# First layer's scan: who copies the destinations, and when rows and marks are prepared

## The chip, the cores and the metric

The kernel runs on one core of one Trainium2 chip. The metric is the device time of one execution in microseconds. The kernel before takes 7915.01 us, the median of 3 runs (7914.08 to 7915.79). All engines are named as in the profile: PE is the matrix engine, DVE the vector engine, ACT the scalar engine, POOL the GpSimd engine, SP the engine that issues loads.

## What is computed

The reference is a graph network of two layers over 6250 nodes with 64 features and 206,250 edges. The change lies in the first of the two, after its edges have been sorted by source node:

```python
h = jnp.maximum(_layernorm(x, axis=-1), 0.0)
# layer 0
head_rel = jnp.concatenate([h[src], relation_emb[edge_type]], axis=-1)
att_scores = jax.nn.sigmoid(head_rel @ att_w + att_b)
aggr_emb = jax.ops.segment_sum(att_scores * h[dst], src, num_segments=6250)
x = x + jnp.tanh(aggr_emb @ W_w.T + W_b)
h = jnp.maximum(_layernorm(x, axis=-1), 0.0)
# layer 1: segment softmax and weighted sum over the same edges
x = x + _L1_gnn_ref(h, edge_index, edge_attr_32, ...)
```

The segment sum runs over edges in the order of their source node. It is computed as a scan: a running sum that is multiplied by 1 where an edge has the same source as the edge ahead of it, and by 0 where a new source begins.

## The kernel before, in words

The kernel has six parts, one after the other, with a barrier of all engines between them: a setup, a histogram of the sources, a counting sort, the first layer's edges, the first layer's nodes, the second layer's edges and then its nodes. The sort writes one record of 100 floats for each edge into main memory, in order of the source: 32 edge attributes, the destination (`DST`), the source (`SRC`), the gate (`GATE`, the sigmoid above), and from `H0` on the 64 features of the destination node.

The change lies in `relation_layer`, the part for the first layer's edges. The sorted stream is cut into 128 runs, one for each partition, and each partition's run into 62 chunks of T = 26 edges. A chunk of records is 128 x 26 x 100 floats, 1300 KB. The chunks are worked in pairs (`loop`: the first and the last pair are written out, the pairs between are a loop on the chip), and `b`, the chunk's number modulo 2, picks the buffer. For each chunk n:

- SP loads the records into `rec[b]` (L753). Ahead of that it waits on `s_add` until the product of chunk n-2, the last reader of that buffer, is done.
- DVE copies the destinations twice, as whole numbers into `idx[b]` (L809) and into `dst_s` (L810), which the second layer reads later, and the sources into `rows` (L811). From two neighbouring columns of `rows` it makes the mark `same` (L812). These four are `prepare`.
- ACT spreads `same` over the 64 features into `keep[b]` (L778, in `mark`).
- DVE copies the carry, the last state of the chunk ahead, into the first column of `add` (L822), multiplies features and gates into `add` (L823), and scans `keep` and `add` into `state[b]` (L829). These three are `scan`.
- ACT transposes the state into `packed[b]` (L790) and issues the store of 832 KB to `sums` (L792).

There are two ways through the part, chosen on the chip by a flag (`either`): one in which POOL gathers the destination's features by `idx`, and one in which they are taken from the record. In the profiled execution no gather of this part ran: it is the second way, `gather` being False. In that way the DVE program is, for each chunk, `prepare(n)` and then `scan(n)`; in the gathering way it is `prepare(n + 1)` and then `scan(n)`. Each engine works through its own program in order; a wait holds back all that stands behind it on its engine.

`Chain` counts the DVE instructions whose completion a later one waits for; `mark` adds one to the count, `then` adds one and waits, `wait` waits for all so far. Its `per_turn` is the number of marks in a pair of chunks.

Of the kernel before, what the change touches and what calls it, by code (L numbers as in the profile page):

```python
# [30 lines left out]
T = 26  # L31
# [9 lines left out]
DST, SRC, GATE, H0 = EC, EC + 1, EC + 2, EC + 4  # L41
# [24 lines left out]
def by_run(stream):  # L66
    return stream[0:STREAM, :].rearrange("(p t) c -> p t c", t=NT)
# [10 lines left out]
def wait(eng, s, n):  # L78

    if not isinstance(n, int) or n > 0:  # L80
        eng.wait_ge(s, n)


def loop(eng, body):


    body(0)
    with eng.Fori(1, PAIRS - 1) as i:
        body(i)
    body(PAIRS - 1)  # L90
# [54 lines left out]
def at_start(i, b=0):  # L145
    return isinstance(i, int) and i == 0 and b == 0


def at_end(i, b=1):
    return isinstance(i, int) and i == PAIRS - 1 and b == 1  # L150
# [568 lines left out]
def relation_layer(k):  # L719


    nc = k.nc
    with ExitStack() as ctx:
        tile, bank, sem = helpers(k, ctx)
        rows = tile("rows", [P, 1 + NT])
        rec = [tile(f"rec_r{b}", [P, T, REC]) for b in range(2)]
        idx = [tile(f"idx_r{b}", [P, T], I32) for b in range(2)]
        got = [tile(f"got_r{b}", [P, T, D]) for b in range(2)]

        keep = [tile(f"keep_r{b}", [P, D, T1]) for b in range(2)]  # L730
        add = tile("add_r", [P, D, T1])
        state = [tile(f"state_r{b}", [P, D, T1]) for b in range(2)]
        packed = [tile(f"packed_r{b}", [P, T, D]) for b in range(2)]
        s_zero, s_idx, s_add, s_state, s_keep, s_packed, s_dve, s_passed = (
            sem(n) for n in ("s_zero_r", "s_idx_r", "s_add_r", "s_state_r", "s_keep_r", "s_packed_r", "s_dve_r", "s_passed_r"))
        s_rec, s_got, s_store = ([sem(f"{n}{b}") for b in range(2)] for n in ("s_rec_r", "s_got_r", "s_store_r"))
        records_v, sums_v = by_run(k.records), by_run(k.sums0)

        def either(eng, body):

            flag = eng.value_load(k.slow[0:1, 0:1], min_val=0, max_val=CHUNKS)
            with eng.If(flag != 0):
                body(True)
            with eng.Else():
                body(False)

        with nc.Block() as block:
            @block.sync
            def _(sp):
                def body(i):  # L750
                    for b in range(2):
                        wait(sp, s_add, 2 * i + b - 1)
                        sp.dma_start(rec[b][:], records_v[:, bass.ds(i * 2 * T + b * T, T), :]).then_inc(s_rec[b], 16)  # L753

                loop(sp, body)

            @block.gpsimd
            def _(pool):
                def body(i):
                    for b in range(2):  # L760
                        n = 2 * i + b
                        wait(pool, s_add, n - 1)
                        pool.wait_ge(s_idx, n + 1)
                        pool.sem_inc(s_passed, 1)
                        for t in range(T):
                            nc.gpsimd.indirect_dma_start(
                                got[b][:, t, :], None, k.h_table,
                                bass.IndirectOffsetOnAxis(ap=idx[b][:, t:t + 1], axis=0)).then_inc(s_got[b], 16)

                either(pool, lambda gather: loop(pool, body) if gather else pool.sem_inc(s_passed, 1))  # L770

            @block.scalar
            def _(act):
                def mark(n, i, b):

                    act.wait_ge(s_idx, n + 1)
                    wait(act, s_state, n - 1)
                    nc.scalar.copy(keep[b][:, :, 1:T1], bc(k.same[:, bass.ds(n * T, T)], 1, D)).then_inc(s_keep, 1)  # L778

                act.wait_ge(s_zero, 4)  # L780
                mark(0, 0, 0)

                def body(i):
                    for b in range(2):
                        n = 2 * i + b
                        if not at_end(i, b):
                            mark(n + 1, i + b, 1 - b)
                        act.wait_ge(s_state, n + 1)
                        wait(act, s_store[b], 16 * i)
                        nc.scalar.copy(packed[b][:], state[b][:, :, 1:T1].rearrange("p d t -> p t d")).then_inc(s_packed, 1)  # L790
                        act.wait_ge(s_packed, n + 1)
                        act.dma_start(sums_v[:, bass.ds(n * T, T), :], packed[b][:]).then_inc(s_store[b], 16)  # L792

                loop(act, body)
                for b in range(2):
                    act.wait_ge(s_store[b], 16 * PAIRS)

            @block.vector
            def _(dve):
                c = Chain(dve, s_dve, 2 * 4)  # L800

                def prepare(n, i, b):

                    t0 = i * 2 * T + b * T
                    dve.wait_ge(s_rec[b], 16 * (i + 1))
                    if at_start(i, b):

                        c.mark(nc.vector.tensor_copy(rows[:, 0:1], rec[b][:, 0:1, SRC]))
                    c.mark(nc.vector.tensor_copy(idx[b][:], rec[b][:, :, DST]))  # L809
                    c.mark(nc.vector.tensor_copy(k.dst_s[:, bass.ds(t0, T)], rec[b][:, :, DST]))  # L810
                    c.then(nc.vector.tensor_copy(rows[:, bass.ds(t0 + 1, T)], rec[b][:, :, SRC]))  # L811
                    nc.vector.tensor_tensor(k.same[:, bass.ds(t0, T)], rows[:, bass.ds(t0 + 1, T)],  # L812
                                            rows[:, bass.ds(t0, T)], ALU.is_equal).then_inc(s_idx, 1)

                def scan(n, i, b, gather):
                    if gather:
                        dve.wait_ge(s_got[b], SCATTERED * (i + 1))
                    h_dst = got[b][:] if gather else rec[b][:, :, H0:REC]
                    if at_start(i, b):
                        c.mark(nc.vector.memset(add[:, :, 0:1], 0.0))  # L820
                    else:
                        c.mark(nc.vector.tensor_copy(add[:, :, 0:1], state[1 - b][:, :, T:T1]))  # L822
                    nc.vector.tensor_tensor(add[:, :, 1:T1], h_dst.rearrange("p t d -> p d t"),  # L823
                                            bc(rec[b][:, :, GATE], 1, D), ALU.mult).then_inc(s_add, 1)
                    c.wait()
                    dve.wait_ge(s_add, n + 1)
                    dve.wait_ge(s_keep, n + 1)
                    wait(dve, s_packed, n - 1)
                    nc.vector.tensor_tensor_scan(state[b][:].rearrange("p d t -> p (d t)"), keep[b][:].rearrange("p d t -> p (d t)"),  # L829
                                                 add[:].rearrange("p d t -> p (d t)"), 0.0, ALU.mult, ALU.add).then_inc(s_state, 1)  # L830
                    dve.wait_ge(s_state, n + 1)

                for b in range(2):
                    nc.vector.memset(keep[b][:, :, 0:1], 0.0).then_inc(s_zero, 2)

                def way(gather):
                    c.begin(0)
                    c.fewer = 0
                    if gather:
                        prepare(0, 0, 0)  # L840

                    def body(i):
                        if not at_start(i):
                            c.begin(i)
                        for b in range(2):
                            n = 2 * i + b
                            if not gather:
                                prepare(n, i, b)
                            elif not at_end(i, b):
                                prepare(n + 1, i + b, 1 - b)  # L850
                            scan(n, i, b, gather)
                        if not at_end(i):
                            c.end()

                    loop(dve, body)

                either(dve, way)
                c.wait()
                c.mark(nc.vector.tensor_copy(k.first_row[:], rows[:, 1:2]))
                c.mark(nc.vector.tensor_copy(k.last_row[:], rows[:, NT:NT + 1]))  # L860
                c.then(nc.vector.tensor_copy(k.tail0[:], state[1][:, :, T]))
# [793 lines left out]
```

## Time and profile before

| | us |
|---|---|
| median of 3 runs | 7915.01 |
| the profiled execution, its own time | 7917.51 |
| its span, first to last instruction | 7915.5 |
| DVE busy in the span | 3690.0 |
| POOL busy | 3227.8 |
| PE busy | 2900.1 |
| ACT busy | 2298.4 |

The share of the span is an average over parts with different limits, so the part that is changed is read for itself. Its first load is issued 3962.36 us from the start of the span, and its last scan ends at 4468.59. In the page's 40 slices it fills slices 21 and 22 and a part of the next: there DVE stands at 9, 6 and 2 tenths of 10, the DMA engines at 7, 7 and 4, and they move 260, 269 and 164 GB/s. PE does nothing there.

In the rows below a group of instructions is given as line, engine, operation, what it writes and reads, and count; a duration is in us where not marked ns.

### The profile page before, as it was taken

How to read it: one execution, taken by the hardware profiler on the slowest of the kernel's cores; microseconds unless marked ns; L12 is line 12 of the kernel's file. 1: busy time of each engine (PE TensorE's matmuls, PEld its weight loads, DVE VectorE, ACT ScalarE, POOL GpSimd, SP SyncE). 2: the span in 40 equal slices, each digit the busy share in tenths (PEclk: the TensorE clock that was granted, in tenths of full speed). 3: DMA queues.
4: the chain of work that ended last, by engine and by line, in shares of the span. 5: the costliest groups of instructions: out<-in, count | busy, mean ns of one | idle time of the engine just before them, and what ended most of it. 6: DMA issues, size and time to landing. Idle time of an engine off the chain costs nothing. (4 is left out here: it accounts for less than half of the span.)

```text
span 7915.5 us, 80068 instructions
## 1 busy us (share of the span) xinstructions
PE 2900.1 (37%) x26720; PEld 2273.8 (29%) x26720; DVE 3690.0 (47%) x6558; ACT 2298.4 (29%) x3161; POOL 3227.8 (41%) x3385
## 2 busy tenths in 40 slices
PE   4744444444444444444300152222223332333324
PEld 3633433433434434334200131111111111112113
DVE  7744434434444444434389624444444444444443
ACT  0111211111111111111156333444444444444432
POOL 0144344344443443443500235555544445555542
PEclk9866666666666666666655555555555555555555
DMA  3011111111111111111177422333332223333310
GB/s 45 29 52 44 47 47 43 47 47 43 49 45 42 50 46 42 50 45 41 39 260 269 164 64 76 88 89 83 83 81 81 81 81 82 89 88 83 83 57 17
DMA packets 459618, 572.08 MB, mean 72 GB/s; under 512 B 349939, under 2 KB 358003, under 8 KB 451632
## 3 DMA queue, kind: packets, MB, share of 16 engines
q1 hardware_dynamic: 309440, 265.27, 12.2%
q0 software_dynamic: 107904, 193.55, 8.5%
q10 hardware_dynamic: 42224, 112.63, 3.7%
q8 instruction: 27, 0.44, 0.0%
q14 instruction: 23, 0.19, 0.0%
HBM read 308.06 MB, written 263.14 MB: 72 GB/s over the span
## 5 line engine op out<-in xcount | busy, mean ns | idle before, releaser
L497 POOL DMA_INDIRECT records<-rec,place x1612 | 1548.7, 961 | 2406.7 <-ACTq L599 1921.1
L1133 POOL DMA_INDIRECT got_a<-kv_table,idx_a x1612 | 1525.0, 946 | 1414.7 <-DVE idx_a L1244 911.6
L685 DVE TENSOR_SCALAR dst_hot<-p_dst,number 128x512 bf16<-128x512 f32 x434 | 308.9, 712 | 1022.0 <-remote 708.6
L1148 PE MATMUL p_a<-ident,flat_attr 128*128 128x128 f32 x434 | 124.3, 434 | 1702.0 <-ACT attr_t L1189 954.4
L529 PE MATMUL p_h<-window,dst_hot 128*128 128x64 bf16 x4836 | 376.6, 216 | 975.2 <-issue 975.2
L518 PE MATMUL p_look<-parts,lo_hot_t 128*128 128x98 bf16 x4836 | 526.8, 247 | 513.4 <-DVE earlier L703 513.0
L580 ACT COPY h_dst<-p_h 128x256 f32<-128x256 f32 x434 | 155.2, 358 | 1912.6 <-remote 1120.2
L703 DVE TENSOR_TENSOR earlier<-p_same,less_b 128x512 bf16<-128x512 f32 x434 | 282.7, 651 | 910.8 <-remote 456.5
L1261 DVE TENSOR_TENSOR prod<-got_a,wide 128x1664 f32<-128x1664 f32 x62 | 117.1, 1888 | 1105.8 <-remote 1104.7
L1148 PEld LDWEIGHTS p_a<-ident,flat_attr 128*128 128x128 f32 x434 | 75.3, 214 | 1741.6 <-ACT attr_t L1189 978.6
L529 PEld LDWEIGHTS p_h<-window,dst_hot 128*128 128x128 bf16 x4836 | 277.9, 112 | 1007.9 <-issue 1007.9
L518 PEld LDWEIGHTS p_look<-parts,lo_hot_t 128*128 128x128 bf16 x4836 | 399.8, 118 | 550.8 <-DVE earlier L703 543.7
L609 ACT COPY lo_hot_t<-p_t 128x512 bf16<-128x512 bf16 x434 | 241.1, 556 | 1025.4 <-PE p_t L542 569.9
L521 PE MATMUL p_look<-hi_hot,earlier 128*128 128x49 bf16 x1612 | 401.8, 249 | 34.5 <-issue 34.5
L1286 DVE TENSOR_TENSOR add_a<-got_a,wide 128x1664 f32<-128x1664 f32 x62 | 186.2, 3004 | 464.3 <-ACT wide L1205 256.6
L1189 ACT COPY attr_t<-p_a 128x512 f32<-128x512 f32 x124 | 66.0, 533 | 1057.5 <-remote 956.4
L638 DVE TENSOR_TENSOR picked<-p_look,hi_hot 128x392 f32<-128x392 f32 x434 | 335.2, 772 | 0.0
L520 PE MATMUL p_look<-hist,lo_hot_t 128*128 128x49 bf16 x2294 | 305.8, 210 | 71.8 <-issue 71.8
L568 PE MATMUL p_place<-hi_hot,lo_hot 128*128 128x49 bf16 x1612 | 234.0, 274 | 238.9 <-DVE parts L695 221.6
L1157 PE MATMUL p_w<-b_row,ones 1*128 1x512 f32 x248 | 209.6, 941 | 280.3 <-ACT soft L1197 144.7
L1253 DVE TENSOR_TENSOR_SCAN wide<-wide,query 128x1836 f32<-128x1836 f32 x62 | 247.4, 3991 | 80.1 <-ACT wide L1179 47.8
L564 PE MATMUL p_same<-lo_hot_t 128*128 128x128 bf16 x1612 | 215.6, 257 | 166.3 <-issue 166.3
(310 smaller groups left out, 8393.3 us busy)
## 6 DMA issues: line engine op xcount, KB each, us to landing
rec_r<-records SPq DMA_DIRECT2D x62, 1300.0 KB, 6.5
sums<-packed_a ACTq DMA_DIRECT2D x62, 936.0 KB
q_starts<-zero_q SPq DMA_DIRECT2D x62, 884.0 KB
qin<-q_starts SPq DMA_DIRECT2D x62, 884.0 KB
sums<-packed_r ACTq DMA_DIRECT2D x62, 832.0 KB, 6.6
records<-rec,place POOLq DMA_INDIRECT x1612
attr_a<-records SPq DMA_DIRECT2D x62, 416.0 KB
got_a<-kv_table,idx_a POOLq DMA_INDIRECT x1612
```

The source lines that it names most:

```text
L497: nc.gpsimd.indirect_dma_start(k.records, bass.IndirectOffsetOnAxis(ap=place[b][:, t:t + 1], axis=0), rec[b][:, t, :], None).then_inc(s_se ...
L518: nc.tensor.matmul(both, at, k.parts[qb][:, part, :, :], start=(part == 0), stop=False)
L520: nc.tensor.matmul(to, at, hist[qb][:, e, :], start=False, stop=False)
L521: last = nc.tensor.matmul(to, earlier[qb][:, j, :], k.hi_hot[b][:, :, g * G + j], start=False, stop=True)
L529: last = nc.tensor.matmul(p_h[:, j * D:(j + 1) * D], dst_hot[qb][:, j * P:(j + 1) * P], window[b][:, part, :], start=(part == 0), stop=(pa ...
L568: last = nc.tensor.matmul(p_place[:, 0:HI], k.lo_hot[b][:, :, t], k.hi_hot[b][:, :, t], start=False, stop=True, skip_group_check=True)
L609: nc.scalar.copy(lo_hot_t[qb][:, 0:size(g) * P], p_t[:, 0:size(g) * P]).then_inc(s_t_copied, 1)
L638: nc.vector.tensor_tensor(picked[:, 0:n, :, :], p_look[gb][:, 0:n * 2 * HI].rearrange("p (g a h) -> p g a h", a=2, h=HI), bc(k.hi_hot[b][: ...
L685: nc.vector.tensor_scalar(dst_hot[qb][:, 0:m * P], p_dst[:, 0:m * P], k.number[:], None, ALU.is_equal).then_inc(s_dst_hot, 1)
L703: nc.vector.tensor_tensor(earlier[qb][:, 0:m, :], p_same[:, 0:m * P].rearrange("p (g e) -> p g e", e=P), bc(k.less_b[:], 1, m), ALU.mult). ...
L1133: nc.gpsimd.indirect_dma_start(got[b][:, t, :], None, k.kv_table, bass.IndirectOffsetOnAxis(ap=idx[b][:, t:t + 1], axis=0)).then_inc(s_got ...
L1253: nc.vector.tensor_tensor_scan(flat, flat, query[b][:].rearrange("p c t -> p (c t)"), 0.0, ALU.mult, ALU.add).then_inc(s_q, 1)
```

## The change

In the way without gathering, DVE no longer copies the destinations: `idx` is written only where POOL gathers, and `dst_s` is written by ACT, in `mark`, ahead of the spreading of `same`. ACT waits there for the chunk's records itself. A new semaphore `s_dst` counts ACT's copies; SP waits for it beside `s_add` ahead of a load, since ACT now reads the buffer too, and so does POOL in the other way. And the way without gathering takes the order of the other: `prepare(0)`, and then for each chunk `prepare(n + 1)` and `scan(n)`. The marks in a pair are 4 now, or 6 with gathering, where there were 8; one wait of the chain behind the loop is gone.

```diff
--- before.py
+++ after.py
@@ -731,8 +731,8 @@
         add = tile("add_r", [P, D, T1])
         state = [tile(f"state_r{b}", [P, D, T1]) for b in range(2)]
         packed = [tile(f"packed_r{b}", [P, T, D]) for b in range(2)]
-        s_zero, s_idx, s_add, s_state, s_keep, s_packed, s_dve, s_passed = (
-            sem(n) for n in ("s_zero_r", "s_idx_r", "s_add_r", "s_state_r", "s_keep_r", "s_packed_r", "s_dve_r", "s_passed_r"))
+        s_zero, s_idx, s_add, s_state, s_keep, s_packed, s_dve, s_passed, s_dst = (
+            sem(n) for n in ("s_zero_r", "s_idx_r", "s_add_r", "s_state_r", "s_keep_r", "s_packed_r", "s_dve_r", "s_passed_r", "s_dst_r"))
         s_rec, s_got, s_store = ([sem(f"{n}{b}") for b in range(2)] for n in ("s_rec_r", "s_got_r", "s_store_r"))
         records_v, sums_v = by_run(k.records), by_run(k.sums0)
 
@@ -750,6 +750,7 @@
                 def body(i):
                     for b in range(2):
                         wait(sp, s_add, 2 * i + b - 1)
+                        wait(sp, s_dst, 2 * i + b - 1)
                         sp.dma_start(rec[b][:], records_v[:, bass.ds(i * 2 * T + b * T, T), :]).then_inc(s_rec[b], 16)
 
                 loop(sp, body)
@@ -761,6 +762,7 @@
                         n = 2 * i + b
                         wait(pool, s_add, n - 1)
                         pool.wait_ge(s_idx, n + 1)
+                        pool.wait_ge(s_dst, n + 1)
                         pool.sem_inc(s_passed, 1)
                         for t in range(T):
                             nc.gpsimd.indirect_dma_start(
@@ -773,6 +775,8 @@
             def _(act):
                 def mark(n, i, b):
 
+                    act.wait_ge(s_rec[b], 16 * (i + 1))
+                    nc.scalar.copy(k.dst_s[:, bass.ds(n * T, T)], rec[b][:, :, DST]).then_inc(s_dst, 1)
                     act.wait_ge(s_idx, n + 1)
                     wait(act, s_state, n - 1)
                     nc.scalar.copy(keep[b][:, :, 1:T1], bc(k.same[:, bass.ds(n * T, T)], 1, D)).then_inc(s_keep, 1)
@@ -797,17 +801,17 @@
 
             @block.vector
             def _(dve):
-                c = Chain(dve, s_dve, 2 * 4)
-
-                def prepare(n, i, b):
+                c = Chain(dve, s_dve)
+
+                def prepare(n, i, b, gather):
 
                     t0 = i * 2 * T + b * T
                     dve.wait_ge(s_rec[b], 16 * (i + 1))
                     if at_start(i, b):
 
                         c.mark(nc.vector.tensor_copy(rows[:, 0:1], rec[b][:, 0:1, SRC]))
-                    c.mark(nc.vector.tensor_copy(idx[b][:], rec[b][:, :, DST]))
-                    c.mark(nc.vector.tensor_copy(k.dst_s[:, bass.ds(t0, T)], rec[b][:, :, DST]))
+                    if gather:
+                        c.mark(nc.vector.tensor_copy(idx[b][:], rec[b][:, :, DST]))
                     c.then(nc.vector.tensor_copy(rows[:, bass.ds(t0 + 1, T)], rec[b][:, :, SRC]))
                     nc.vector.tensor_tensor(k.same[:, bass.ds(t0, T)], rows[:, bass.ds(t0 + 1, T)],
                                             rows[:, bass.ds(t0, T)], ALU.is_equal).then_inc(s_idx, 1)
@@ -834,20 +838,18 @@
                     nc.vector.memset(keep[b][:, :, 0:1], 0.0).then_inc(s_zero, 2)
 
                 def way(gather):
+                    c.per_turn = 2 * (3 if gather else 2)
                     c.begin(0)
                     c.fewer = 0
-                    if gather:
-                        prepare(0, 0, 0)
+                    prepare(0, 0, 0, gather)
 
                     def body(i):
                         if not at_start(i):
                             c.begin(i)
                         for b in range(2):
                             n = 2 * i + b
-                            if not gather:
-                                prepare(n, i, b)
-                            elif not at_end(i, b):
-                                prepare(n + 1, i + b, 1 - b)
+                            if not at_end(i, b):
+                                prepare(n + 1, i + b, 1 - b, gather)
                             scan(n, i, b, gather)
                         if not at_end(i):
                             c.end()
@@ -855,7 +857,6 @@
                     loop(dve, body)
 
                 either(dve, way)
-                c.wait()
                 c.mark(nc.vector.tensor_copy(k.first_row[:], rows[:, 1:2]))
                 c.mark(nc.vector.tensor_copy(k.last_row[:], rows[:, NT:NT + 1]))
                 c.then(nc.vector.tensor_copy(k.tail0[:], state[1][:, :, T]))
```

The way without gathering, on DVE before, at the first two chunks (the number behind a buffer's name is `b`):

```order
L811 COPY rows<-rec_r0 128x26
L812 TENSOR_TENSOR same<-rows 128x26 [waits s_dve_r]
L820 MEMSET add_r 128x64
L823 TENSOR_TENSOR add_r<-rec_r0 128x64x26
L829 SCALAR_TENSOR_TENSOR state_r0<-keep_r0,add_r 128x1728 [waits s_keep_r,s_add_r,s_dve_r]
L809 CAST idx_r1<-rec_r1 128x26 [waits s_rec_r1,s_state_r]
L810 CAST dst_s<-rec_r1 128x26
L811 COPY rows<-rec_r1 128x26
L812 TENSOR_TENSOR same<-rows 128x26 [waits s_dve_r]
L822 COPY add_r<-state_r0 128x64
L823 TENSOR_TENSOR add_r<-rec_r1 128x64x26
L829 SCALAR_TENSOR_TENSOR state_r1<-keep_r1,add_r 128x1728 [waits s_keep_r,s_add_r,s_dve_r]
```

The same place on DVE now:

```order
L815 COPY rows<-rec_r0 128x26
L816 TENSOR_TENSOR same<-rows 128x26 [waits s_dve_r]
L815 COPY rows<-rec_r1 128x26 [waits s_rec_r1]
L816 TENSOR_TENSOR same<-rows 128x26 [waits s_dve_r]
L824 MEMSET add_r 128x64
L827 TENSOR_TENSOR add_r<-rec_r0 128x64x26
L833 SCALAR_TENSOR_TENSOR state_r0<-keep_r0,add_r 128x1728 [waits s_keep_r,s_add_r,s_dve_r]
L815 COPY rows<-rec_r0 128x26 [waits s_rec_r0,s_state_r]
L816 TENSOR_TENSOR same<-rows 128x26 [waits s_dve_r]
L826 COPY add_r<-state_r0 128x64
L827 TENSOR_TENSOR add_r<-rec_r1 128x64x26
L833 SCALAR_TENSOR_TENSOR state_r1<-keep_r1,add_r 128x1728 [waits s_keep_r,s_add_r,s_dve_r]
```

The wait for `s_rec` of a chunk's records stood behind the scan of the chunk ahead of it; now it stands one whole `scan` earlier, ahead of the carry, product and scan of the chunk ahead. Both copies of the destinations are gone from DVE.

The same way on SP before, the loop and what is ahead of it:

```order
L753 DMA rec_r0<-records 128x2600
L753 DMA rec_r1<-records 128x2600
L88 UNCONDITIONAL_BRANCH
L88 ISA
L753 ISA [waits s_add_r]
L753 DMA rec_r0<-records 128x2600
L753 ISA [waits s_add_r]
L753 DMA rec_r1<-records 128x2600
```

And on SP now:

```order
L754 DMA rec_r0<-records 128x2600
L754 DMA rec_r1<-records 128x2600
L88 UNCONDITIONAL_BRANCH
L88 ISA
L754 ISA [waits s_dst_r,s_add_r]
L754 DMA rec_r0<-records 128x2600
L754 ISA [waits s_dst_r,s_add_r]
L754 DMA rec_r1<-records 128x2600
```

The loads stand where they stood, behind the product of the chunk two ahead; the wait for ACT's copy has joined it.

## Rows read from the trace of the kernel before

**Rows 1.** Stretches (length; busy by engine; PE clock, DMA share, GB/s): the first layer's edges.

```profile
3962.00:4476.00 514.00, 0.00 (x0) 0.00 (x0) 471.56 (x440) 307.63 (x124) 0.00 (x0) 0.50 0.77 263
```

**Rows 2.** Groups by line (busy us, mean ns | idle before), 3950 to 4470 us.

```profile
L829 DVE TENSOR_TENSOR_SCAN state_r<-keep_r,add_r 128x1728 f32<-128x1728 f32 x62 | 233.0, 3758 | 4.9
L790 ACT COPY packed_r<-state_r 128x1664 f32<-128x1664 f32 x62 | 215.3, 3472 | 2.1 <-DVE state_r L829 2.1
L823 DVE TENSOR_TENSOR add_r<-rec_r 128x1664 f32<-128x1664 f32 x62 | 196.1, 3162 | 0.0
L778 ACT COPY keep_r<-same 128x1664 f32 (+1 forms) x62 | 98.1, 1583 | 237.9 <-DVE same L812 237.9
```

**Rows 3.** Timeline (start, duration, engine, line, [idle before]), one chunk from 4202 us.

```profile
4202.13 0.18 DVE L809 CAST idx_r<-rec_r 128x26 int32<-128x26 f32 x1
4202.26 0.18 DVE L810 CAST dst_s<-rec_r 128x26 f32 x1
4202.40 0.18 DVE L811 COPY rows<-rec_r 128x26 f32 x1
...
4202.95 3.16 DVE L823 TENSOR_TENSOR add_r<-rec_r 128x1664 f32<-128x1664 f32 x1
...
4204.60 3.45 ACT L790 COPY packed_r<-state_r 128x1664 f32<-128x1664 f32 x1
4206.15 3.76 DVE L829 TENSOR_TENSOR_SCAN state_r<-keep_r,add_r 128x1728 f32<-128x1728 f32 x1
4206.28 8.65 SPq L753 DMA_DIRECT2D rec_r<-records  x2
4208.21 0.34 ACTq L792 DMA_DIRECT2D sums<-packed_r  x1
4210.44 0.18 DVE L809 CAST idx_r<-rec_r 128x26 int32<-128x26 f32 x1 [0.53 <-DVE state_r L829]
```

**Rows 4.** Waits of SP (us in total, times, longest), 4000 to 4450 us.

```profile
SPq L753 <- DVE add_r L823: 417.1, 56, 7.7
```

**Rows 5.** One line, L753, its loads from issue to landing.

```profile
DMA to landing us min/median/max: 5.4/6.5/8.6
```

**Rows 6.** Timeline of SP, issues of the first three loads.

```profile
3962.36 0.34 SPq L753 DMA_DIRECT2D rec_r<-records  x1
...
3962.76 0.43 SPq L753 DMA_DIRECT2D rec_r<-records  x1
...
3971.94 0.34 SPq L753 DMA_DIRECT2D rec_r<-records  x1
```

**Rows 7.** DMA issues (KB each, us to landing), the same three loads, one stretch each.

```profile
rec_r<-records SPq DMA_DIRECT2D x1, 1300.0 KB, 5.7
...
rec_r<-records SPq DMA_DIRECT2D x1, 1300.0 KB, 8.6
...
rec_r<-records SPq DMA_DIRECT2D x1, 1300.0 KB, 5.4
```

**Rows 8.** Timeline of DVE at the first chunk.

```profile
3968.07 0.15 DVE L808 COPY rows<-rec_r 128x1 f32<-128x1 f32 x1 [5.33 <-DMA rec_r<-records]
...
3968.32 0.17 DVE L811 COPY rows<-rec_r 128x26 f32<-128x26 f32 x1
...
3968.71 3.06 DVE L823 TENSOR_TENSOR add_r<-rec_r 128x1664 f32<-128x1664 f32 x1
```

**Rows 9.** Timeline, the last scan of the part.

```profile
4464.83 3.76 DVE L829 TENSOR_TENSOR_SCAN state_r<-keep_r,add_r 128x1728 f32<-128x1728 f32 x1
```

**Rows 10.** DMA issues, the last store but one, issued at 4466.54 us.

```profile
sums<-packed_r ACTq DMA_DIRECT2D x1, 832.0 KB, 3.4
```

**Rows 11.** Stretches: around the third load alone, and one chunk.

```profile
3971.80:3979.30 7.50, 0.00 (x0) 0.00 (x0) 7.37 (x7) 3.03 (x2) 0.00 (x0) 0.50 0.50 178
4200.00:4208.10 8.10, 0.00 (x0) 0.00 (x0) 7.89 (x8) 5.04 (x3) 0.00 (x0) 0.50 0.80 272
```

## The prediction

> **What bounds the kernel now.** The change touches only the part for the first layer's edges, so I read that part alone, in five views. First the table by stretches [rows 1]: of 514.0 us DVE is busy 471.6, ACT 307.6, and PE and POOL not at all, while the DMA engines are 77% busy. DVE is the bound, DMA is second. Then the groups by line [rows 2]: for each of 62 chunks DVE spends 3758 ns on the scan and 3162 ns on the product, 6.92 us of a chunk; ACT spends 3.47 and 1.58 us, and waits 237.9 us in all for the mark. Then the timeline of one chunk [rows 3]: 8.31 us from one copy to the next, of which 0.53 is idle; that idle comes at every second chunk, so it is the turn of the loop. Over the whole part a chunk takes (4464.83 + 3.76 - 3968.07) / 62 = 8.07 us [rows 8, 9].
>
> The fourth view is the one that decides here: when records arrive. SP waits for the product of the chunk two ahead, 417.1 us in 56 waits [rows 4]: each load is issued as soon as its buffer is free, and never earlier. It starts 0.17 us after the product ends (4202.95 + 3.16 = 4206.11, load at 4206.28 [rows 3]; 3968.71 + 3.06 = 3971.77, load at 3971.94 [rows 6, 8]) and lands 5.4 to 8.6 us later, 6.5 in the median [rows 5]. Now its first reader is DVE's copy of chunk n+2, which stands behind scan n, product n+1 and scan n+1, some 3.8 + 8.1 = 11.9 us behind the product that freed the buffer. So nobody waits for a load but the first [rows 8].
>
> **The change part by part.**
>
> *Two copies leave DVE.* From copy to copy it is 0.13 and 0.14 us in the loop [rows 3]; 62 x 0.27 = 16.7 us less DVE time, if DVE stays the bound. The wait taken out behind the loop is a single one, worth some tenths of a us: nothing.
>
> *One copy joins ACT.* No row shows ACT copying 128x26. It cannot be below nothing, since it adds an instruction; above it is bounded by ACT's copy of 128x1664, 1.58 us [rows 2]. It is as small as DVE's 0.18 us copies [rows 3], so I take 0.2. Either way ACT has 3.47 + 1.58 + 0.34 for the issue + at most 1.58 = 7.0 us to do in a chunk, under any period below. It costs nothing on the path.
>
> *SP waits for that copy too.* ACT makes the copy of chunk n ahead of the packing of chunk n-1, and SP needs it only for the load of chunk n+2, after product n. ACT reaches it at the latest when its store of chunk n-2 is issued, about 7.9 us after product n-2; SP asks two periods after that product, over 16 us. Nothing. If this cover went, every load would be late by what is missing.
>
> *Rows and marks are prepared a chunk ahead.* This is the term. DVE's order is now: scan n-1, wait for the records of chunk n+1, rows and mark of n+1, carry, product n, scan n. But the load of chunk n+1 is issued only when product n-1 is done, and between them DVE has only scan n-1, 3.76 us. The load needs 5.4 or more. So the wait that nobody had becomes one for each chunk, with carry, product and scan queued behind it although their own data has long been there; and since the next load waits for that product, it closes into a circle through DVE, SP and the DMA:
>
> - product n-1 ends, SP issues: 0.17 us [rows 3];
> - the load lands: L;
> - DVE goes on: 0.01 us at the first load (3962.36 + 5.7 = 3968.06 against 3968.07 [rows 6 to 8]), plus one register instruction that now stands behind the wait, about 0.04 (0.13 from copy to copy in the loop against 0.25 / 3 = 0.08 in the code written out [rows 3, 8]): 0.05;
> - from the copy of the rows to the product: 4202.95 - 4202.40 = 0.55 [rows 3];
> - the product: 3.16 [rows 3].
>
> The period is L + 3.93 us. The scan lies inside the load.
>
> *What L is.* The nearest row is the third load: alone on the DMA engines, the first two having landed by 3962.76 + 8.6 = 3971.36 and it starting at 3971.94; it takes 5.4 us [rows 6, 7]. In the steady state before, loads take 6.5 [rows 5] since a store starts 1.9 us into each (4208.21 against 4206.28 [rows 3]). In the new circle the store comes at another place: packing starts when the scan ends, 3.8 us after the product, takes 3.45, and the store starts 0.16 after it (4204.60 + 3.45 = 4208.05 to 4208.21 [rows 3]): 7.4 us after the product, when the load (landed at 0.17 + 5.4 = 5.6) is done. Alone a store takes 3.4 us [rows 10], until 10.8; the next load starts at about 9.5. Of some 5 us in which load and store lie together now, 1.3 remain. The present overlap costs 6.5 - 5.4 = 1.1 us, so this one costs up to 0.3; since it is a store's tail beside a load's first us, I take 0.1. L = 5.5, the period 9.43 us.
>
> On the page "DMA: Bandwidth & Descriptors", section "Rules for kernel authors", the Trainium skill advises issuing a DMA early and waiting on its semaphore late; this change leaves the issue where it is and waits earlier. By that rule the trace agrees: 6.5 us of landing cost nothing while the wait stood 11.9 us behind the issue. The same page's "Anatomy of one DMA" section prices a transfer at about 2.0 us plus its bytes at 436 GB/s, measured on another issuing path; for 1300 KB that is an estimate of 5.05 us, by which the period would be 8.98 and the time 7971, against 5.4 in the row.
>
> *The sum.* The first product comes later too: the second load is now waited for ahead of it. 3971.36 + 0.01 + (3968.71 - 3968.32 = 0.39) + 3.06 = 3974.8, against 3971.8 before [rows 6 to 8]. Then follow 60 periods, for products 1 to 60, since loads 2 to 61 are in the circle: 60 x 9.43 = 565.8, to 4540.6. The end is as before, one scan, carry and product of the last chunk, and its scan: 3.80 + 0.16 + 3.20 + 3.76 = 10.9, to 4551.5. Before it was 4464.83 + 3.76 = 4468.6 [rows 9]. So the part takes 82.9 us more. What follows has no reason to change: same work, and PE's granted clock is already at 0.50, the lower of the two levels, all through this part [rows 1]. The profiled execution took 7917.51 us for a span of 7915.5; with 82.9 it comes to 8000.4. The median of the runs shown is 2.5 lower, so the forecast is 7998 us, 1.05% slower.
>
> **The rivals.**
>
> *A. Loads stay as slow as now.* L = 6.5: period 10.43, 60 us more, 8058. For it: that is the median of all loads, and the DMA engines are 80% busy through a chunk now [rows 11]. Against it: that share is load and store together; the third load kept the engines busy only for 0.50 x 7.5 = 3.75 us [rows 11], and the new period moves the store out of the load's way and lowers the share.
>
> *B. The records are there in time, and DVE's saving shows: faster.* The mechanism is that of the copies taken off DVE, at 0.27 us a chunk: 7915.0 - 16.7 = 7898. It decides where a load lands inside the scan, L of 3.6 us or less, and the change breaks even where 60 x (L + 3.93) equals the old 482.7 us, at L = 4.1. For it: DVE is the bound by every busy figure, and a load's data takes the engines just 3.75 us. Against it: no load of the 62 landed in under 5.4 us [rows 5].
>
> *C. Loads get faster than any seen.* With less traffic L might go to 5.0, the period to 8.93: 30 us less than forecast, 7968. Against it: the third load was alone already.
>
> *D. ACT or the new wait of SP sets the period.* It would take more than 9.4 us of ACT work in a chunk, against 5.4 plus the copy; each 0.1 us above the period costs 6 us. Nothing in the rows speaks for it.
>
> **How the numbers follow.** Forecast with L between 5.1 and 6.0: 0.78 (7974 to 8028). A, with L from 6.0 up: 0.10. C: 0.05. B, or anything that ends at or below the present time: 0.05, of which 0.03 faster by over 0.2% and 0.02 within. D: 0.02. What a measurement of this kernel can tell from no change is about 0.2%, 16 us. The range takes the forecast and the nearer parts of A and C, L of 5.05 to 6.25: 7971 to 8043. Slower is 0.78 + 0.10 + 0.05 + 0.02 = 0.95.
>
> **What would show it.** In the profile after, a new wait: DVE's copy of the rows for the DMA of the records, at about 0.17 + 5.5 + 0.05 - 3.8 = 1.9 us a time, some 115 us in 60 waits. DVE busy in the part falls by 62 x 0.36 = 22 us, while the part grows from 514 to 597 us. The landing of the loads falls from 6.5 to about 5.5 in the median, and the DMA share from 0.80 to below 0.70 in a chunk. ACT's wait for the mark grows. The prediction is wrong if DVE does not wait for the records, wrong in size if L is not 5.4 to 5.6, and wrong in its parts if ACT's copy takes over 0.4 us or SP is seen waiting for it.

## The result, and the profile after

The changed kernel takes 8015.49 us (median of 6 runs, 8013.79 to 8019.73), the kernel before 7914.55 in the runs beside it (6 runs, 7909.68 to 7915.79). The ratio is 1.0129, with a 95% interval of 1.0116 to 1.0142: slower by 101 us, where 83 had been forecast. The time lies inside the range, 17.5 us above the single forecast.

First the place. The profiled execution took 8016.51 us, 99.0 more than that of before. From the landing of the first records to the end of the last scan it was 4468.59 - 3968.07 = 500.5 us [rows 8, 9]. The rows that answer to these in the timeline of the changed kernel (start, duration, engine, line, operation, what ended the idle time):

```profile
3959.43 32.05 SPq L754 DMA_DIRECT2D rec_r<-records  x5
...
3965.24 0.15 DVE L812 COPY rows<-rec_r 128x1 f32<-128x1 f32 x1 [5.43 <-DMA rec_r<-records]
...
3968.49 0.18 DVE L815 COPY rows<-rec_r 128x26 f32<-128x26 f32 x1 [2.79 <-DMA rec_r<-records]
...
3968.89 3.05 DVE L827 TENSOR_TENSOR add_r<-rec_r 128x1664 f32<-128x1664 f32 x1
...
4552.03 3.14 DVE L827 TENSOR_TENSOR add_r<-rec_r 128x1664 f32<-128x1664 f32 x1
...
4562.45 3.76 DVE L833 TENSOR_TENSOR_SCAN state_r<-keep_r,add_r 128x1728 f32<-128x1728 f32 x1
```

Now it is 4566.21 - 3965.24 = 601.0 us. These 100.5 us are the whole loss; all else together is 1.5 us shorter. The second load is waited for ahead of the first product, as forecast: the product ends 12.5 us after the first load's issue, where it was 9.4 [rows 6, 8]. From there to the end of product 60, at 4555.17, it takes 583.2 us, 9.72 for each of 60 chunks.

Where the time went within a chunk shows in the groups by line (busy us, mean ns | idle time ahead of it and what ended it), beside [rows 2]:

```profile
L833 DVE TENSOR_TENSOR_SCAN state_r<-keep_r,add_r 128x1728 f32<-128x1728 f32 x62 | 233.0, 3758 | 4.9
L794 ACT COPY packed_r<-state_r 128x1664 f32<-128x1664 f32 x62 | 214.3, 3456 | 227.1 <-DVE state_r L833 227.1
L827 DVE TENSOR_TENSOR add_r<-rec_r 128x1664 f32<-128x1664 f32 x62 | 194.3, 3134 | 0.0
L782 ACT COPY keep_r<-same 128x1664 f32 (+1 forms) x62 | 98.1, 1582 | 0.4 <-DVE same L816 0.4
L779 ACT CAST dst_s<-rec_r 128x26 f32 (+1 forms) x62 | 14.7, 237 | 94.8 <-ACT packed_r L794 49.7 <-DMA rec_r<-records 45.0
...
L815 DVE COPY rows<-rec_r 128x26 f32 (+1 forms) x62 | 11.4, 184 | 133.5 <-DMA rec_r<-records 133.5
```

No instruction became slower. New is the last row: 133.5 us in which DVE waits for records, beside 5.4 us for the first load; before, it waited for the first load alone, 5.3 us [rows 8]. ACT's new copy takes 237 ns in the mean, and nobody waits for it. SP still waits for the product alone, as in [rows 4] (us in all, times, longest):

```profile
SPq L754 <- DVE add_r L827: 513.4, 57, 9.4
```

One turn of the circle, in the timeline of the changed kernel (to hold beside [rows 3]):

```profile
4202.16 3.14 DVE L827 TENSOR_TENSOR add_r<-rec_r 128x1664 f32<-128x1664 f32 x1
...
4205.42 3.76 DVE L833 TENSOR_TENSOR_SCAN state_r<-keep_r,add_r 128x1728 f32<-128x1728 f32 x1
4205.47 9.91 SPq L754 DMA_DIRECT2D rec_r<-records  x2
4209.29 3.48 ACT L794 COPY packed_r<-state_r 128x1664 f32<-128x1664 f32 x1 [3.80 <-DVE state_r L833]
4211.17 0.18 DVE L815 COPY rows<-rec_r 128x26 f32 x1 [1.99 <-DMA rec_r<-records]
...
4211.74 3.15 DVE L827 TENSOR_TENSOR add_r<-rec_r 128x1664 f32<-128x1664 f32 x1
4212.93 0.34 ACTq L796 DMA_DIRECT2D sums<-packed_r  x1
```

The product ends at 4205.30; the load is issued 0.17 us later; the scan is over at 4209.18; DVE then stands 1.99 us until the records are there, and the next product starts 0.57 us behind that. The store is issued at 4212.93, when this load has landed and the next is not yet issued (4214.89 + 0.17). Load and store mostly part, and both land sooner than before, where a store took 6.6 us in the median. The landings of the loads (L754), and below them those of the stores (L796), min/median/max:

```profile
DMA to landing us min/median/max: 5.4/5.7/8.7
...
DMA to landing us min/median/max: 3.4/3.4/4.5
```

Loads fell from 6.5 [rows 5] to 5.7 us; yet the kernel is slower, since of DVE's work only the scan, 3.76 us, still runs beside each load, and the rest of the load is waited for.

### The profile page after: what moved, and what is told of

Read it like the earlier page. It is cut to its first block and busy times, and to the rows that moved or that the text cites. A ratio compares the mean times of both kernels' runs of the same rounds, so it can differ in the third digit from the quotient of the medians.

```text
span 8014.6 us, 80123 instructions
## 1 busy us (share of the span) xinstructions
PE 2904.0 (36%) x26720; PEld 2271.2 (28%) x26720; DVE 3671.0 (46%) x6434; ACT 2316.7 (29%) x3223; POOL 3228.8 (40%) x3385
## 3 DMA queue, kind: packets, MB, share of 16 engines
q1 hardware_dynamic: 309440, 265.27, 11.7%
## 5 line engine op out<-in xcount | busy, mean ns | idle before, releaser
L794 ACT COPY packed_r<-state_r 128x1664 f32<-128x1664 f32 x62 | 214.3, 3456 | 227.1 <-DVE state_r L833 227.1
```

## The experiments

The theory: the new place of DVE's wait closes a circle (product, load, rows and mark, product), whose period is the landing of the load plus some 4 us; the move of the copies has no part in the loss. The rivals: ACT's copy with the waits on it costs the time; or preparing rows and marks ahead costs by itself, wherever its wait stands.

The experiments lie on three chips, on which the kernel before takes different times: 7909.62 us beside the first four experiments, 7869.54 beside the loads of 20 edges and the first small store, 7872.43 beside the last four (beside the first result it was 7914.55). Differences are therefore taken against it on the same chip, and between experiments in the profile of this part alone, from the start of the first scan to that of the last, 61 chunks. That stretch is 4464.83 - 3971.86 = 493.0 us before, and 4562.45 - 3972.03 = 590.4 in the changed kernel; a second profile of the changed kernel, on another chip, gave 588.5.

**Rows and marks in their own chunk again.** ACT's copy and SP's wait stay.

```diff
-                    prepare(0, 0, 0, gather)
+                    if gather:
+                        prepare(0, 0, 0, gather)
...
-                            if not at_end(i, b):
+                            if not gather:
+                                prepare(n, i, b, gather)
+                            elif not at_end(i, b):
                                 prepare(n + 1, i + b, 1 - b, gather)
```

> The changed kernel with one part undone: without gathering, DVE prepares rows and marks in their own chunk again; ACT keeps the copy of the destinations and SP its new wait. Theory (the wait for the records, 1.9 to 2.8 us a chunk, is all of the loss): DVE waits for no load but the first, two copies of 0.13 and 0.14 us a chunk are gone, a chunk takes 8.07 - 0.27 = 7.80 us, so 7914.6 - 16.7 = 7898 us. Rival (ACT's copy ahead of the mark, or SP's wait for it, is what costs): about 8015 us, as the changed kernel. Second rival (the copies on DVE were hidden in its gaps): 7915 us.

Measured: 7897.49 us, ratio 0.9983 (0.9974 to 0.9992): not only the loss is gone, the kernel is 12 us faster than before. The stretch is 482.4 us. The row of the copy, in the groups by line, and the landing of the loads:

```profile
L815 DVE COPY rows<-rec_r 128x26 f32 (+1 forms) x62 | 11.3, 183 | 20.4 <-DVE state_r L833 16.1
...
DMA to landing us min/median/max: 5.4/6.6/8.4
```

DVE waits for no load in the loop, with loads that land later (6.6) than in the changed kernel (5.7). SP does wait for ACT's copy here, 131.2 us in 58 waits, but then for the product too, which ends at least 3.2 us after that copy; each load is still issued within 0.18 us of the product's end. So ACT's copy and SP's wait cost nothing that shows, and the whole loss is in the order on DVE. The saving is smaller than worked out, 10.6 us of the stretch instead of 16.7; the reason is below.

**Rows and marks a chunk ahead, but behind the product.** `ahead` is `prepare(n + 1)`; it now stands between the product and the scan of chunk n.

```diff
+                    if ahead:
+                        ahead()
                     c.wait()
                     dve.wait_ge(s_add, n + 1)
```

> The changed kernel with rows and marks still prepared a chunk ahead, but behind the product of the chunk instead of ahead of its carry: carry n, product n, rows and mark n+1, scan n. Theory (not the preparing ahead costs, but where its wait stands): the load of n+1 was issued a whole chunk, some 7.8 us, before DVE asks for it and needs 6.5, so no wait is left; rows and mark take as long as in their own chunk, about 7898 us, between 7885 (if their gaps fill) and 7905. Rival (rows and marks ahead cost by themselves, by a dependency between DVE's instructions or by ACT's mark running beside the scan): near 8015 us.

Measured: 7893.91 us, ratio 0.9979 (0.9970 to 0.9988); the stretch is 4448.0 - 3972.8 = 475.2 us. Its timeline, the row of the copy in its groups, and its loads' landing:

```profile
4202.88 3.17 DVE L827 TENSOR_TENSOR add_r<-rec_r 128x1664 f32<-128x1664 f32 x1
4205.96 0.18 DVE L815 COPY rows<-rec_r 128x26 f32 x1
4206.07 0.34 ACTq L796 DMA_DIRECT2D sums<-packed_r  x1
4206.23 7.97 SPq L754 DMA_DIRECT2D rec_r<-records  x2
...
4206.59 3.76 DVE L835 TENSOR_TENSOR_SCAN state_r<-keep_r,add_r 128x1728 f32<-128x1728 f32 x1
...
L815 DVE COPY rows<-rec_r 128x26 f32 (+1 forms) x62 | 11.2, 180 | 1.2 <-DMA rec_r<-records 0.9
...
DMA to landing us min/median/max: 5.4/7.4/8.5
```

With the changed kernel this makes the cleanest pair of the study. The preparing is as far ahead as in the changed kernel; only the wait stands behind the product instead of ahead of the carry. Store and load are now issued 0.16 us apart, and the load lands in 7.4 us in the median, 1.6 us later than in the changed kernel (7.35 and 5.75). Yet DVE waits 0.9 us for loads in all instead of 133.5, and the kernel is some 117 us faster (100.9 above the kernel before, and 15.7 below). Preparing ahead costs nothing; waiting for the load one product too early costs it all. The rule of the Trainium skill weighed ahead of the result ("DMA: Bandwidth & Descriptors", "Rules for kernel authors": issue early, wait late) is borne out by this pair.

**Ahead, with both copies still on DVE.**

```diff
+                    c.mark(nc.vector.tensor_copy(idx[b][:], rec[b][:, :, DST]))
+                    c.mark(nc.vector.tensor_copy(k.dst_s[:, bass.ds(t0, T)], rec[b][:, :, DST]))
...
-                    nc.scalar.copy(k.dst_s[:, bass.ds(n * T, T)], rec[b][:, :, DST]).then_inc(s_dst, 1)
...
-                        wait(sp, s_dst, 2 * i + b - 1)
```

> The changed kernel with the other part undone: rows and marks a chunk ahead, but DVE makes both copies of the destinations as before, and ACT and SP have neither copy nor wait. Theory (the circle of product, load and preparing sets the period, and DVE's instructions behind the load's landing stand in it): the two copies, 0.27 us a chunk, lie in the circle, 60 x 0.27 = 16 us on top of 8015.5: 8032 us. Rival (ACT's copy or SP's wait is what costs): 7915 us, as before.

Measured: 8018.22 us, ratio 1.0135 (1.0119 to 1.0150): the loss is there in full without ACT's copy, so the rival about ACT falls once more. But the copies in the circle cost 0.08 us a chunk (stretch 4571.0 - 3975.6 = 595.4 against 590.4), not the 0.27 of the expectation. The reason lies in the step from landing to first instruction. Here it is the copy into `idx`, whose addresses are fixed; in the changed kernel it is the copy of the rows, whose address is worked out by a register instruction behind the wait. In the changed kernel's trace that instruction (line, count, duration in ns as min/median/max) is the first thing DVE does when the records have landed; L809 has none behind the wait in this run:

```profile
L815 DVEq FUSED_REGOPS  x58: 80/80/93, 3987.1 to 4541.8; - x58
```

Taken chunk by chunk from the timelines and the landings between 4000 and 4500 us (50 and 51 chunks, means): from landing to first copy 0.024 us here and 0.147 there, from first copy to product 0.86 and 0.57, landing 5.61 and 5.71, period 9.81 and 9.74. Of the 0.29 us that the copies take, 0.12 come back because the register instruction now runs beside a copy, and 0.10 because the load lands sooner; why it does was not tried.

**ACT copies the sources too**, on top of rows and marks in their own chunk.

```diff
-                    c.then(nc.vector.tensor_copy(rows[:, bass.ds(t0 + 1, T)], rec[b][:, :, SRC]))
+                    dve.wait_ge(s_dst, n + 1)
...
+                    nc.scalar.copy(k.dst_s[:, bass.ds(n * T, T)], rec[b][:, :, DST])
+                    nc.scalar.copy(rows[:, bass.ds(n * T + 1, T)], rec[b][:, :, SRC]).then_inc(s_dst, 1)
```

> Rows and marks in their own chunk, as in the experiment that undoes the preparing ahead, and ACT copies the sources into the rows as well as the destinations; DVE keeps only the mark. From the copy of the rows to the mark it is 0.32 us on DVE, so a chunk is expected at 7.80 - 0.32 = 7.48 us and the kernel at 7898 - 20 = 7878 us. Rival (DVE now waits for ACT, which copies only after its store is issued, or the DMA engines, 80% busy at 8.07 us a chunk, slow the loads until DVE waits): 7898 us or above.

Measured: 7895.45 us, ratio 0.9981 (0.9972 to 0.9990), not to be told apart from the version without this step, where 20 us less had been expected; the stretch is 475.6 us, 6.8 less. The mark is now the first DVE instruction of a chunk:

```profile
L818 DVE TENSOR_TENSOR same<-rows (+1 forms) x62 | 11.5, 186 | 37.1 <-DVE state_r L835 31.1 <-ACT rows L782 6.0
```

DVE waits for ACT only at the first chunk (6.0 us), and for no load in the loop, so the rival of the expectation isn't the reason. The idle time around the scan is. Behind it, the first chunk left out, it grew from 20.4 us ahead of the copy of the rows to 31.1 ahead of the mark, 0.18 us a chunk; ahead of it, from 5.3 to 8.1 us, 0.05 a chunk. Against these stand the 0.34 us that the missing copy gives (from first instruction to product 0.57 and 0.23 us), so 0.11 us a chunk is left, the 6.8 us of the stretch. The idle time behind the scan fits the same cause as above: register instructions of 0.09 and 0.04 us stand ahead of the mark (L818), and no copy runs beside them. Why the scan itself starts later was not tried.

**Less to load.** The order of the changed kernel, but each load from the third on brings only 20, 13 or 4 of the 26 edges of a run; the rest of the buffer keeps older records.

```diff
-                        sp.dma_start(rec[b][:], records_v[:, bass.ds(i * 2 * T + b * T, T), :]).then_inc(s_rec[b], 16)
+                        m = T if at_start(i) else 20
+                        sp.dma_start(rec[b][:, 0:m, :], records_v[:, bass.ds(i * 2 * T + b * T, m), :]).then_inc(s_rec[b], 16)
```

> The changed kernel, order untouched, but each load from the third on brings 20 of the 26 edges of a run (1000 of 1300 KB); the rest of the buffer keeps the records of an earlier chunk. All else is computed as ever. Theory (the period is the landing of the load plus 4.0 us): the third load kept the DMA engines busy for 3.75 us, 6/26 less is 0.87 us less landing, so 60 x 0.87 = 52 us less, 7963 us, and DVE's waits for the records fall from 122.7 us to about 71. Rival (the time lies in the order on DVE or in ACT, not in the load): 8015 us.

> The changed kernel itself, on the chip of the next three runs, to compare them on one chip. From the start of the first scan to the start of the last the part took 590.4 us in its first profile (9.68 us for each of 61 chunks); the same is expected here within 3 us, since this part's engines run the same work.

> The changed kernel with each load from the third on cut to 13 of 26 edges (650 KB); the rest of the buffer keeps the records of an earlier chunk. With 20 of 26 the landing fell from 5.71 to 5.15 us, 0.094 us for an edge, and the period from 9.74 to 9.18. Theory (circle: period = landing + 4.03 us): landing 4.5, period 8.5, the part about 520 us from first to last scan. Rival (the landing hardly depends on the bytes and the rest is the order on DVE): above 545 us.

> The same with 4 of 26 edges (200 KB). Theory: landing about 3.6 us, which with the 0.17 us to the issue is inside the scan of 3.76, so the circle is broken, DVE waits for almost no load, and the period stops at what DVE itself needs, 7.9 us as where rows and marks are prepared in their own chunk: the part about 482 us, not the 464 us that landing + 4.03 would give. Rival (the new order on DVE costs by itself): DVE waits for no load and the part still stays above 500 us.

The changed kernel itself ran on one chip with 13 and 4 edges, each of them once; 20 edges ran on another, where the stretch of a kernel that ran on both (the small store, below) differs by 0.8 us. The highest landing in each row below is that of the second load, which is whole. Who waited for the loads, and their landing; first the changed kernel (7973.7 us):

```profile
  DVE rows L815: 131.5, 61
...
DMA to landing us min/median/max: 5.3/5.7/8.5
```

20 of 26 edges (7941.14 us):

```profile
  DVE rows L816: 100.3, 61
...
DMA to landing us min/median/max: 4.8/5.2/8.6
```

13 of 26 (7903.63 us):

```profile
  DVE rows L816: 66.3, 61
...
DMA to landing us min/median/max: 3.8/4.6/8.6
```

4 of 26 (7868.18 us; the kernel before takes 7872.43 here):

```profile
  DVE rows L816: 18.9, 31
...
DMA to landing us min/median/max: 2.4/3.9/8.5
```

| edges | stretch, us | mean landing | mean period | period - landing | landing of the third load |
|---|---|---|---|---|---|
| 26 | 588.5 | 5.65 | 9.69 | 4.04 | 5.4 |
| 20 | 557.3 | 5.15 | 9.18 | 4.03 | 4.9 |
| 13 | 523.8 | 4.57 | 8.61 | 4.04 | 3.9 |
| 4 | 485.4 | 3.75 | 7.98 | 4.23 | 2.4 |

(means over 49 to 54 chunks from 4000 us on; the third load runs alone, after the first two have landed and before the first store is issued.) The period follows the landing one to one while it is the circle that bounds, and leaves it only where the load lands about when the scan ends (0.17 + 3.75 against 3.80): there the period comes to DVE's own 7.9 us and DVE waits for a load in half the chunks. So the new order by itself costs little or nothing: 485.4 us, beside 482.4 on another chip with rows and marks in their own chunk. The size was off for 20 edges: the stretch fell by 31 us, where 52 had been expected, because the landing fell by 0.50 us and not by 0.87. The 0.87 came from the share of time in which the engines move a load's data, 3.75 us for 26 edges. Alone, loads fall by 0.5, 1.5 and 3.0 us where that share gives 0.87, 1.9 and 3.2: it is too much by far for 6 edges, and nearly right for 22. In the mean the landing falls less still, by 1.90 us for 22 edges. The shorter the period, the longer store and load lie side by side: 1.1 us of each load with 26 edges, 3.2 us with 4 (means, from issues and landings). That the store makes the rest of the difference is likely, but was not run by itself. For 13 and 4 edges, whose landing was read off the 20, the expectation holds within 4 us.

**A store of 1 column in 26.** Stores are cut to 32 KB; what they leave out is written as zeros during the sort.

```diff
-                        act.dma_start(sums_v[:, bass.ds(n * T, T), :], packed[b][:]).then_inc(s_store[b], 16)
+                        act.dma_start(sums_v[:, bass.ds(n * T, 1), :], packed[b][:, 0:1, :]).then_inc(s_store[b], 16)
```

> The changed kernel with the store of the sums cut to 1 column in 26 (32 of 832 KB); what is left out is written as zeros during the sort, which may move that part, so the part for the first layer's edges is read by itself in the profile. Theory (the landing of 5.7 us instead of 5.4 is the tail of the store of the chunk ahead, which still runs when the load starts): landing 5.4, the period 0.3 us less, the part 18 us shorter, 583 instead of 601 us from the first record's landing to the last scan. Rival (5.7 is what a load takes by itself in the long run, and 5.4 was one lucky load): the part stays within 4 us of 601.

> The changed kernel with the store cut to 1 column in 26, the rest written as zeros during the sort, now on the same chip as the changed kernel. In its first profile the part took 580.9 us from first to last scan, against 590.4 for the changed kernel on another chip, with a landing of 5.53 against 5.71. If the store's tail is the cause, the difference stays 8 to 11 us on one chip; if the chips differ, it goes below 4 us.

Measured: a stretch of 580.9 us in the first profile and 4535.2 - 3955.1 = 580.1 in the second, 8.4 us below the changed kernel on the same chip as the second. The loads, in the second:

```profile
DMA to landing us min/median/max: 5.3/5.5/8.7
```

The mean landing falls from 5.65 to 5.52. So the tail of the store of the chunk ahead makes some 0.13 us a chunk of the landing, about half of what lies above the 5.4 us of the one load read before; the other half is the load's own, in the long run. Neither end of the first expectation holds (18 us, or under 4), since both causes have a part; the second, 8 to 11, does.

## Why the prediction was right, and where it was off

*The mechanism.* The waits of DVE, the circle, and ACT and SP off the path are as foretold, and runs show it: with the order undone in two ways, the loss is gone while the copies stay on ACT; with the order kept, the loss stays while the copies are back on DVE.

*The sum.* The period was 9.72 us and not 9.43; 60 x 0.29 = 17.4 us, which is the distance of 100.5 from 82.9. By its terms:

- product to issue, 0.17: holds (0.17 in the mean);
- landing, 5.5: mis-sized, and outside the 5.4 to 5.6 that the prediction itself set as its mark. It was 5.71 in the mean, 60 x 0.21 = 13 us. 5.4 came from a single load, the lowest of all 62, and 0.1 for the store's tail was about right (0.13 by the small store). One load's landing was taken for what loads take in the long run;
- landing to first copy, 0.05: mis-sized. It was 0.15, 60 x 0.10 = 6 us. The register instruction behind the wait was priced by the distance of two copies in the loop, where the copies hide a part of it; by itself it takes 0.08 us;
- first copy to product, 0.55: 0.57, 1 us;
- the product, 3.16: 3.13, 1.5 us less.

Two smaller figures of the prediction are off without moving the sum: the 11.9 us count from the product's end, and from the load's issue it is 11.7; and the old 482.7 us come to 482.9 by the terms given, which leaves the break-even at 4.1.

*The copies off DVE*, priced at 16.7 us where DVE is the bound: the run with rows and marks in their own chunk shows 10.6 us of the stretch. From first copy to product a chunk lost 0.25 us (0.82 to 0.57), but the gaps ahead of the first copy grew by 4 us in all, from 16.4 to 20.4, as they did ahead of the mark in the run where ACT copies the sources. 62 x 0.25 - 4 leaves 11 us.

*The rivals.* A (landing 6.5) would have needed store and load side by side; they part, and the DMA share fell from 0.80 to 0.60 in the stretch from 4200 to 4290 us:

```profile
4200.00:4290.00 90.00, 0.00 (x0) 0.00 (x0) 66.61 (x49) 49.35 (x28) 0.00 (x0) 0.50 0.60 220
```

B, the faster side, priced a landing of 3.6 us or less, with break-even at 4.1; with 13 edges of 26 the landing is 4.57 and the kernel is 31 us slower than before on that chip, with 4 edges it is 3.75 and the kernel 4 us faster, by single runs too close to call. The break-even lies between, as priced, but was not met more closely. C (landing 5.0) wasn't seen; the lowest load of the changed kernel took 5.4. D: ACT's copy took 0.24 us and set nothing.

*What the profile was to show.* DVE's wait: 115 us forecast, 133.5 measured. The landing: 5.5, and 5.7. DVE's busy time in the part was to fall by 22 us and fell by 17.7 (471.6 to 453.9): 22 added up the copies' durations of 0.18 us, which overlap [rows 3]. One sign failed: ACT's wait for the mark was to grow, and it fell from 237.9 us [rows 2] to 0.4. ACT now finds the mark done, since it comes to it late, behind the packing, and waits for the scan instead (227.1 us).

*The page's price.* By its formula, measured on another issuing path, the Trainium skill ("DMA: Bandwidth & Descriptors", "Anatomy of one DMA") gave an estimate of 5.05 us for this load. Alone it took 5.4 here, and 5.71 in the mean with the tail of a store beside it. For a load of 200 KB the same formula gives an estimate of 2.5 us. Alone it took 2.4, close to the estimate, and 3.75 in the mean with a store beside it. Where they differ, the measurement decides.

## What to carry to other kernels

Before work is moved a step ahead in an in-order program, ask for each of its waits when the thing waited for is started: with two buffers, a load that is released by the product of one step cannot be waited for ahead of the product of the next without a wait in every step for all that it takes beyond the work between (here the scan, 3.76 us of a load of 5.7). The same preparing, put behind the product instead of ahead of it, cost nothing and made a kernel 0.2% faster than the one before (7893.91 us, ratio 0.9979). And a small instruction taken off the bounding engine gives back less than its slot, where the address arithmetic of the next instruction ran beside it: 0.17 us of 0.27 here.

## What was not expected of the hardware

- A load of 1300 KB that has the DMA engines nearly to itself lands in 5.65 to 5.71 us in the mean (5.52 where the store is cut to 32 KB), 6.6 with a store issued within 2 us of it, and 7.4 (median) with a store issued 0.16 us ahead of it.
- Cutting that load to 4 edges of 26, by 85% of its bytes, took the mean landing from 5.65 to 3.75 us only, while the store lay beside it for longer, 3.2 us instead of 1.1; alone on the engines, the landing went from 5.4 to 2.4 us.
- A register instruction of 0.08 us that works out an address behind a wait put 0.12 us on DVE's path (0.147 against 0.024 from landing to first copy). Where a copy runs ahead, a part of it is hidden: copies follow one another at 0.13 us in the loop, and at some 0.08 in the code written out [rows 3, 8].
